# ViT layer on one core: GpSimd's rstd and VectorE's normalisation moved within the feed-forward step, late values moved ahead of projections in attention

## The edit

In attention the values of groups 1 and 2 are issued right behind the scores of their slot; group 0 stays behind projections and transposes. In the feed-forward GpSimd's step begins with rstd of pair r+2, where it ended with rstd of pair r+3. VectorE's step begins with the last sum of pair r-1 and the first copy of pair r+1, and the normalisation comes behind them.

```diff
@@ attention, TensorE's steps
                 for s in range(SLOTS):
                     for i, p in images_due(SCORES_AT, pair, s):
                         scores(i, p)
+                    for i, g in images_due(VALUES_AT, pair, s):
+                        if g > 0:
+                            values_of(i, g)
                     for q, t in pairs_due(QK_AT, pair, s):
                         qk_project(q, t)
                     for q, a in pairs_due(V_AT, pair, s):
@@
                     for q, k in pairs_due(Z_AT, pair, s):
                         z_transpose(q, k)
                     for i, g in images_due(VALUES_AT, pair, s):
-                        values_of(i, g)
+                        if g == 0:
+                            values_of(i, g)
@@ feed-forward, GpSimd's steps
             def steps(g, r):
+                if pair_live(*later(g, r, 2)):
+                    rstd_of(*later(g, r, 2))
                 if pair_live(*later(g, r, 1)):
                     for c in range(FC):
                         low(*later(g, r, 1), c)
-                if pair_live(*later(g, r, 3)):
-                    rstd_of(*later(g, r, 3))
@@ feed-forward, VectorE's steps
             def steps(g, r):
-                if pair_live(*later(g, r, 2)):
-                    normalise(*later(g, r, 2))
                 if pair_live(*later(g, r, -1)):
                     finish(*later(g, r, -1), 2)
                 if pair_live(*later(g, r, 1)):
-                    for c in range(3):
+                    high(*later(g, r, 1), 0)
+                if pair_live(*later(g, r, 2)):
+                    normalise(*later(g, r, 2))
+                if pair_live(*later(g, r, 1)):
+                    for c in range(1, 3):
                         high(*later(g, r, 1), c)
                 if pair_live(g, r):
                     finish(g, r, 0)
```

## The program it belongs to

```python
h = patch_embedding(x) + position                     # 64 x 198 x 192
q, k, v = heads(layernorm(h) @ Wqkv.T + b)            # 12 heads of 16, rotary embedding on q and k
attn = softmax(causal(q @ k.T / 4))
h = h + (attn @ v) @ Wo.T + bo
z = layernorm(h)
patch tokens (192 an image): h + gelu(z @ W1 + b1) @ W2 + b2      # 192 -> 768 -> 192
class tokens (6 an image):   h + a gated choice of two small experts
```

## Baseline

| what | before |
|---|---|
| median of 3 runs | 1571.25 us (1569.9 to 1572.0) |
| the profiled execution | 1569.24 us, span 1567.5 us |
| TensorE matmuls busy | 1485.4 us, 95% |
| VectorE busy | 1180.9 us, 75% |
| GpSimd busy | 834.9 us, 53% |
| ScalarE busy | 656.0 us, 42% |
| from 600 to 1,100 us (attention): TensorE, VectorE | 496.25 us, 380.41 us of 500 |
| from 1,140 to 1,500 us (feed-forward): TensorE, VectorE | 347.97 us, 308.75 us of 360 |

### Profiler output for the unedited kernel

How to read it: one execution, slowest core, us unless ns; L and a number is a source line. 1 busy time by engine, 2 the same in 40 slices (tenths; PEclk the granted TensorE clock), 3 DMA queues, 4 the chain that set the end, 5 groups by cost and what they waited for, 6 DMA issues and landing times. The chain is left out here.

```text
span 1567.5 us, 41390 instructions
## 1 busy us (share of the span) xinstructions
PE 1485.4 (95%) x13094; PEld 1225.3 (78%) x13094; DVE 1180.9 (75%) x6064; ACT 656.0 (42%) x1465; POOL 834.9 (53%) x1950
## 2 busy tenths in 40 slices
PE   5789999999999999999999999999699999999978
PEld 4667777777777777777777777776599999999967
DVE  3478878888788878887888878754388888888851
ACT  1234455454544454444545454434333333333321
POOL 4335565556555555556555655543265666666530
PEclk9799999999999999999999999999899999999979
DMA  5566546655576546654666456430531111111110
GB/s 187 105 125 123 128 99 119 135 133 102 111 132 130 117 99 135 126 128 100 117 134 136 103 110 123 83 77 16 127 120 46 53 53 45 48 58 45 46 31 8
DMA packets 79092, 153.46 MB, mean 98 GB/s; under 512 B 12850, under 2 KB 53465, under 8 KB 78553
## 3 DMA queue, kind: packets, MB, share of 16 engines
q1 hardware_dynamic: 78906, 151.17, 44.8%
HBM read 59.47 MB, written 19.46 MB: 50 GB/s over the span
## 5 line engine op out<-in xcount | busy, mean ns | idle before, releaser
L654 ACT ACTIVATE probsT<-ps_t 128x536 f32<-128x536 f32 x384 | 236.2, 615 | 306.2 <-PE ps_t L545 306.2
L464 PE MATMUL ps_c<-conv_w,x 128*128 128x192 f32 (+1 forms) x1536 | 322.2, 342 | 20.6 <-POOL v L384 13.4
L771 DVE CUSTOM_DVE_ANT_0 junk<-ps_s,mask 70x198 f32<-70x198 f32 x768 | 272.6, 355 | 0.9 <-issue 0.9
L430 POOL TENSOR_TENSOR pool_carrier<-eps 1x1 f32<-1x1 f32 x384 | 70.7, 184 | 374.7 <-ACT probsT L654 374.7
L1032 POOL TENSOR_TENSOR hidden_lo<-hidden,hidden_hi 128x384 fp32r<-128x384 f32 x192 | 205.0, 1087 | 113.0 <-DVE hidden_hi L1170 113.0
L464 PEld LDWEIGHTS ps_c<-conv_w,x 128*128 128x128 f32 (+1 forms) x1536 | 227.4, 171 | 45.4 <-issue 22.5
L434 POOL TENSOR_SCALAR_AFFINE_SELECT probsT<-probsT 128x256 f32<-128x256 f32 (+1 forms) x768 | 251.3, 346 | 0.0
L769 DVE CUSTOM_DVE_ANT_0 junk<-ps_s,mask 128x128 f32<-128x128 f32 x768 | 219.6, 286 | 8.2 <-issue 6.0
L1118 ACT ACTIVATE hidden<-f_ps,b 128x384 f32<-128x384 f32 x192 | 112.2, 584 | 241.6 <-PE f_ps L1067 151.9
L1067 PE MATMUL f_ps<-f_zT,w_hi 128*128 128x384 f32 x576 | 182.2, 344 | 14.9 <-DVE f_zT L1163 14.9
L768 DVE MEMSET carrier<- 1x1 f32 x768 | 45.3, 59 | 188.1 <-PE ps_s L529 180.5
(11 more groups left out here) (154 smaller groups left out, 3022.1 us busy)
## 6 DMA issues: line engine op xcount, KB each, us to landing
x<-in_x SPq DMA_DIRECT2D x64, 594.0 KB, 5.7
qk<-qk_high SPq DMA_DIRECT2D x256, 148.5 KB, 5.4
qk<-qk_low SPq DMA_DIRECT2D x128, 148.5 KB, 7.2
hres<-h SPq DMA_DIRECT2D x32, 384.0 KB, 5.1
f_h<-h_patch SPq DMA_DIRECT2D x32, 288.0 KB, 2.9
out<-result SPq DMA_DIRECT2D x64, 96.0 KB, 1.6
h_patch<-hres SPq DMA_DIRECT2D x64, 91.5 KB
a<-in_a SPq DMA_DIRECT2D x2, 2880.0 KB
```

The source lines that it names most:

```text
L464: mm = pe.matmul(ps_c[0:rows, t * D:(t + 1) * D], x[:, a, c, at:at + rows], conv_w[:, c, :], start=(c == 0), stop=(c == KC - 1))
L654: act.activation(probsT[:, p_slot(image, p), :, :], ps_t[:, :, 0:T + T1], ACT.Exp, scale=SCALE)\
L771: dve.tensor_tensor_reduce(junk[0:T1, e, T0:T0 + T], ps_s[e][0:T1, T0:T0 + T], mask1[:, :], -1.0, 1e38, ALU.add, ALU.min, negmax[0:T1, a, ...
```

## On the chip

About level: a run takes 0.32% less time than it did.

| what | before | changed |
|---|---|---|
| median | 1569.85 us (6 runs) | 1565.34 us (6 runs, 1563.43 to 1566.8) |
| ratio | | 0.9968, 95% interval 0.9955 to 0.9981 |
| span of the profiled execution | 1567.5 us | 1565.1 us |
| 1,140 to 1,500 us: TensorE, VectorE busy | 347.97, 308.75 of 360 us | 340.33, 330.54 of 360 us |
| a feed-forward step, mean of the last 28 | 11.92 us | 11.92 us |

The kernel became 4.5 us faster, where 18.5 us were forecast (from the 1571.25 us of the first three runs; all six runs of before have a median of 1569.85 us). A step is counted from one aggregation of moments to the next, a slot from one group of scores to the next.

A forecast was written before the change was run, and what follows sets the result against it. The prediction took TensorE's matmuls to bound both stages: 1571.25 us less 13.4 us (feed-forward) and 5.1 us (attention) gave 1552.7 us, said as 1552.5, range 1541 to 1564 us.

The forecast's parts named there:

- the transposes' wait going as well: Fast edge of the range: in the feed-forward the transposes' wait for z goes too, 10 us more gain.
- a third of the 18.5 us: Slow edge of the range: only a third of the forecast gain arrives; the edge was given as 1564 us.
- The GpSimd edit: Feed-forward: rstd still follows the six subtractions of the pair before, only the loop's edge moves; given nothing.
- Sum and copy in VectorE's idle time: Feed-forward: put into VectorE's 1.33 us idle for rstd, they bring the fourth GELU about 2 us earlier; 0.42 us wait goes.
- z comes at about the same time or a little later, so I leave the wait at the transposes as it is: Feed-forward: the transposes' weight load keeps its wait for z, 0.30 us a step (7.5 us over 25 steps).
- the term of 13.4 us: Feed-forward gain: the first layer's products lose their 0.42 us wait for zT in each of 32 steps.
- The way to the slower side: Feed-forward: sum, copy and rstd lengthen side by side, z 0.9 us later; 1581 us; slower by over 0.2%: 0.06.
- Attention: Two of twelve slots: values behind scores save 0.08 us each, two places a pair, 32 pairs: 5.1 us.
- The later projection of V: Attention: the moved projection comes about 0.6 us later, which VectorE was expected to absorb.

## Afterwards

### Why the prediction missed

**The outcome, and its cause.** The whole measured gain comes from attention: with the attention edit alone the kernel took 1562.88 us, 7.1 us less than before. The feed-forward edits alone took 1570.76 us, ratio 1.0006 (0.9997 to 1.0016): TensorE lost its wait for the transposed z (zT), 0.42 us a step, and got one of 0.67 us for z itself, and a step stayed at 11.92 us. z came later because VectorE's normalisation now ran beside a subtraction of GpSimd, which the early copy had set going. The forecast was 1552.5 us, with a range from 1541 to 1564; 1565.34 us lies outside. The edges of the range did not quite follow from their own reasons: the transposes' wait going as well gives 1543 us, and a third of the 18.5 us gives 1565 us.

**The GpSimd edit was put at nothing.** The prediction said that its order of work stays the same. It does; rstd still follows the six subtractions. VectorE waits for rstd 0.2 us in six of 25 steps. That edit alone was not run.

**Sum and copy in VectorE's idle time make the products' wait for zT go: right.** It was 10.4 us over 25 steps and is gone. The reason given was that the first copy must come early, so that the fourth GELU comes about 2 us earlier. It did, 2.63 us behind the moments and not 4.79 us, but it need not: with the copy put back behind the normalisation, and only the sum ahead, the fourth GELU came at 3.84 us, the wait for zT was gone too, and the kernel took 1540.01 us. What counts is that 1.1 us of VectorE's stream stands in the time in which it waited.

**"z comes at about the same time or a little later, so I leave the wait at the transposes as it is": this step failed.** It carried the term of 13.4 us, which measured as nothing. From the moments to z it took 2.24 us before and 3.11 us after, and the transposes, which waited 0.30 us by their weight load, waited 0.99 us (24.7 us over 25 steps). 0.71 us of that is the normalisation, 1.67 us where it took 0.96 us: the early copy sets GpSimd's first subtraction going at about the same moment, from 0.10 us before it to 0.16 us behind its start. One tile of the three then takes 1.03 to 1.14 us in place of 0.37 us. It is the first where the subtraction starts with it or ahead of it, and the second where the first tile has already started. With a wait that keeps the two apart, and nothing else changed, the kernel took 1551.18 us and a step 11.45 us. The tile that pays ends about 0.11 us after the subtraction does. This fits what the Trainium skill says in "SBUF — State Buffer", section "Who interferes with whom": the two engines share a pair of ports, and whoever issues first keeps it for the whole instruction, scalar operations in a two-port mode included. The prediction had not looked at what the copy would set going.

**The price was read from the wrong engine.** The prediction took TensorE's matmuls as the bound and multiplied TensorE's wait of 0.42 us by 32. But before the change VectorE waited for one thing only in a step, rstd (1.28 us, all 25 steps), and for nothing from the normalisation to the next moments: its loop set the step. The edits took 1.24 us of that wait away. VectorE spent it again: its busy time rose by 0.7 us a step (308.75 to 330.54 us of 360), and it waited 0.42 us a step for the sixth GELU, which in turn stood behind the late z.

**The rest of the loss is the place in the loop.** Once z and the sixth GELU set the step, all that stands between that GELU and z counts, and the sum and the copy had been moved into that stretch. With the sum put back behind the normalisation and the copy left ahead, the kernel took 1553.48 us although the normalisation still took 1.6 us; VectorE no longer waited for the sixth GELU. With the copy put back and the sum left ahead it took 1540.01 us, a step of 11.02 us, in which TensorE waits for nothing. Either one ahead of the normalisation gains; both together gain nothing. That the loop before and the loop after both come to 11.9 us is chance; the kernels between them show that nothing holds the step there.

**The way to the slower side was half right.** The prediction's strongest rival named z coming 0.9 us later, and z came 0.87 us later. It expected sum and copy to get longer beside rstd; they took 0.32 to 0.36 us an instruction, as short as they get. It charged that delay less 0.42 us to every step, 15 us in all. The rest of the step, from z to the next moments, got shorter by the same 0.87 us (9.67 to 8.80 us), so the step neither gained nor lost.

**Attention: right in kind, too small in size.** The prediction gave 0.08 us to each of two places a pair, 5.1 us in all. The slots got 0.15 and 0.13 us shorter, and the edit alone gave 7.1 us; over all twelve slots of a pair it was 0.24 us, since one slot in which nothing moved got 0.03 us longer, for a reason that stays open. The term counted only how much later the values start after full-width matmuls (0.49 against 0.40 us). Behind the values of one of the slots there is a second part: the first output projection takes 0.43 us where values precede it and 0.38 us where the transpose does. Moving one group alone gave 3.3 us and shortened its slot alone. The Trainium skill, "TensorEngine Tiling (Array Packing)", section "Key Properties", says that changing the tiling mode drains TensorE; the times fit that, since scores (two row groups) next to values (four column groups) save one passage through full-width matmuls, but a drain as such does not show in them. The later projection of V cost nothing that the slot with it showed: that slot got shorter as well.

### What to carry to other kernels

Before work is moved into an engine's idle time, follow what it releases: here a copy of 0.35 us set another engine going just beside the instruction on which everything waited, and took about half of what there was to gain. Price an edit by the engine that never waits except in one closed loop, and not by the waits of another that hang on it. When a wait goes and the step doesn't get shorter, write down the loop that now sets it, part by part, and ask of every piece in it whether it could stand behind the result that closes the loop. On TensorE, try matmuls of small tiles next to each other; here that gave 0.13 to 0.15 us a place.

### What the runs showed of the hardware

A scalar operation of VectorE with a single tensor from memory (128x192, float32) takes 0.37 us, and 1.03 us when GpSimd's subtraction of 1.01 us has started 0.09 us earlier; the 96 of the kernel with the added wait, where the two are kept apart, span only 0.373 to 0.382 us. In the steady steps of the changed kernel (1,180 to 1,440 us), of the three additions of a sum, the one with both inputs in SBUF takes 0.36 to 0.37 us alone and 0.78 to 0.89 us beside a subtraction, and the ones with an input in PSUM 0.32 to 0.36 us in either case:

```profile
1300.46 0.36 DVE L1183 TENSOR_TENSOR result<-f_ps,b 128x192 f32<-128x192 f32 x1
1300.51 1.02 POOL L1036 TENSOR_TENSOR hidden_lo<-hidden,hidden_hi 128x384 fp32r<-128x384 f32 x1 [0.29 <-DVE hidden_hi L1174]
1300.85 0.89 DVE L1185 TENSOR_TENSOR result<-result,f_h 128x192 f32<-128x192 f32 x1
```

One passage fewer from small tiles through full-width matmuls and back is worth 0.13 to 0.15 us of TensorE at a granted clock of 1.00.
